# Attention with two group norms and four convolution sweeps: last norm table, projections and dummy products around the second image's keys

**Profiler page.** How to read it: one execution, slowest core, us unless ns; L and a number is a source line. 1 busy time by engine, 2 the same in 40 slices (tenths; PEclk the granted TensorE clock), 3 DMA queues, 4 the chain that set the end, 5 groups by cost and what they waited for, 6 DMA issues and landing times.

```text
span 415.2 us, 13028 instructions; the slowest of 8 cores (413.5 to 415.2 us)
## 1 busy us (share of the span) xinstructions
PE 391.7 (94%) x5480; PEld 311.7 (75%) x5480; DVE 309.6 (75%) x874; ACT 155.4 (37%) x325; POOL 187.6 (45%) x166
## 2 busy tenths in 40 slices
PE   8976879999999999999999998999999989999997
PEld 3555666776777777767777663889999989999996
DVE  3989375868977977878888996666666666666675
ACT  1863345755655665656545586600000000000000
POOL 8400027886789899859959101022211101114332
PEclk9998569999999999999999999999999999999999
DMA  7348791341242331231210001300000000000111
GB/s 192 127 126 241 187 225 54 90 127 41 90 111 59 90 103 40 66 102 41 65 40 2 2 2 24 151 4 3 4 4 2 3 4 3 2 4 3 44 54 75
DMA packets 14341, 27.04 MB, mean 65 GB/s; under 512 B 1690, under 2 KB 10090, under 8 KB 14154
## 3 DMA queue, kind: packets, MB, share of 16 engines
q1 hardware_dynamic: 14246, 26.19, 21.6%
q10 hardware_dynamic: 36, 0.02, 0.0%
HBM read 16.78 MB, written 9.31 MB: 63 GB/s over the span
## 4 chain that ended last, share of the span: by engine, by line
PE 79%; DVE 15%; issue 3%; ACT 2%; DVEq 0%; ACTq 0%
PE ps_t L1220 14%; PE ps_t L1017 11%; PE ps_m L1220 11%; PE ps_o L1220 10%; PE ps_m L1003 10%; PE ps_o L1145 9%; DVE row_max L805 5%; PE ps_o L1042 2%; PE ps_o L1049 2%; PE ps_o L1162 2%; DVE sums L518 1%; DVE parts L822 1%; DVE stats L799 1%; DVE recip L882 1%; PE ps_k L1077 1%
## 5 line engine op out<-in xcount | busy, mean ns | idle before, releaser
L805 DVE TENSOR_REDUCE row_max<-ps_m 128x1 f32<-128x512 f32 x208 | 123.1, 636 | 40.6 <-PE ps_m L1003 40.3
L706 ACT ACTIVATE probs<-ps_t 128x512 f32<-128x512 f32 x177 | 96.6, 595 | 65.9 <-PE ps_t L1017 65.6
L518 POOL TENSOR_TENSOR sums<-probs 128x1024 f32<-128x1024 f32 x23 | 54.6, 2376 | 88.2 <-ACT probs L706 88.2
L1003 PE MATMUL ps_m<-kstack,qstack 96*128 96x256 f32 x384 | 85.2, 303 | 3.4 <-DVE row_max L805 3.4
L518 POOL TENSOR_TENSOR sums<-sums,probs 128x1024 f32<-128x1024 f32 x36 | 85.5, 2376 | 6.2 <-ACT probs L706 1.4
L1017 PE MATMUL ps_t<-qstack,kstack 98*128 98x256 f32 x354 | 80.3, 310 | 4.2 <-DVE norm L794 2.5
L1017 PEld LDWEIGHTS ps_t<-qstack,kstack 98*128 98x128 f32 x354 | 55.7, 194 | 23.9 <-issue 15.5
L1003 PEld LDWEIGHTS ps_m<-kstack,qstack 96*128 96x128 f32 x384 | 63.0, 199 | 7.9 <-DVE row_max L805 5.4
L612 POOL COPY state<-before 128x104 f32<-128x104 f32 x44 | 12.1, 274 | 104.9 <-DVE before L967 104.9
L1145 PE MATMUL ps_o<-probs,v 128*32 128x256 f32 x768 | 52.2, 388 | 0.0
L1220 PE MATMUL ps_o<-before,w_pairs 128*64 128x91 f32 x960 | 47.7, 241 | 0.0
(11 more groups left out here) (144 smaller groups left out, 464.9 us busy)
## 6 DMA issues: line engine op xcount, KB each, us to landing
parts_of_k_and_q<-parts SPq DMA_DIRECT2D x29, 256.0 KB, 3.2
kstack<-parts_of_k_and_q SPq DMA_DIRECT2D x17, 256.0 KB, 3.6
qstack<-parts_of_k_and_q SPq DMA_DIRECT2D x12, 256.0 KB, 3.1
kstack<-parts_of_k_and_q SPq DMA_DIRECT2D x17, 128.0 KB, 3.5
x_all<-x_dram SPq DMA_DIRECT2D x4, 512.0 KB, 8.0
w_later<-sweep_dram SPq DMA_DIRECT2D x1, 1728.0 KB, 8.0
qstack<-parts_of_k_and_q SPq DMA_DIRECT2D x12, 128.0 KB, 2.8
out_dram<-out_cols SPq DMA_DIRECT2D x3, 416.0 KB, 2.4
```

Source lines behind the costliest of these rows:

```text
L518: engine.tensor_tensor(sums[:, place, :], first, probs[:, tile % P_RING, :], ALU.add).then_inc(s_add[adder], 1)
L706: nc.scalar.activation(probs[:, n % P_RING, 512 * half:512 * half + 512], score_bank(2 * n + half)[0][:, :], ACT.Exp, scale=SCALE).then_in ...
L805: vec.tensor_reduce(row_max[:, p % 2, w, half:half + 1], ps_m[m % M_RING][:, 0:n * L], AX.X, ALU.max).then_inc(s_mr, 1)
L1003: last = mm(ps_m[m % M_RING][:, L * k:L * k + L], qstack[0:PARTS, p % Q_RING, h, 128 * qt:128 * qt + 128], kstack[0:PARTS, PLACE[j], h, :] ...
```

**Timings so far.**

| | us |
|---|---|
| median of 3 runs (lowest to highest) | 417.68 (417.22 to 419.78) |
| profiled execution, its own time | 416.97 |
| its span on the slowest core (all cores) | 415.2 (413.5 to 415.2) |
| TensorE busy in the span | 391.7 (94%) |
| VectorE busy | 309.6 (75%) |
| ScalarE busy | 155.4 (37%) |
| GpSimd busy | 187.6 (45%) |

**Reference program.**

```python
def _gn(v, G=32, eps=1e-5):            # group norm, 4 channels a group, no weights
    g = v.reshape(B_, G, C_ // G, H_, W_)
    m, s = mean(g, (2, 3, 4)), var(g, (2, 3, 4))
    return ((g - m) / sqrt(s + eps)).reshape(v.shape)

def _L0_conv_ref(x, w_in, b_in, w_out, b_out):   # x: (104, 128, 16, 16), 26 images a sample, 4 heads
    q = xt @ wq.T + bq                           # 256 positions of each image
    kv = xt[:, idx].reshape(B, T, Kn * L, c)     # the 3 or 4 neighbouring images
    k, v = kv @ wk.T + bk, kv @ wv.T + bv
    scores = einsum('btqhd,btkhd->bthqk', qh, kh) / sqrt(dh) + key_bias
    out = einsum('bthqk,btkhd->btqhd', softmax(scores), vh)
    return out @ w_out.T + b_out

def _L1_conv_ref(x, w_down, w_up, w_right, w_left):
    ...                                          # four sweeps: new = cur + relu(conv1d(prev, w))

x = x + _L0_conv_ref(_gn(x), ...)
x = x + _L1_conv_ref(_gn(x), ...)
```

**Patch.** Three things are changed at the start of the attention.

- Projections are grouped by need. A job was one image (its keys and query together where it has both); now a job is a listed set of parts of several images: the keys of images 4 and 5 together, then of 6 and 7, and five projections of queries and keys (query 5, key 10, queries 7, 8 and 10) go to slots 1, 2 and 5. Banks, slots of the hi and lo parts, and the order in which parts are written and read back are changed with them.
- The third norm table: the statistics of its nine images are all taken in slot -5 (four of them were spread over slots -12 to -9), its first average on TensorE comes after the first image's max product at the beginning of slot -4, its stages lie in slots -5, -4, -3 and -2 (before: -5, -4, -3 and -1), and those of -4 to -2 come on VectorE ahead of the slot's row maxima.
- In slot -4, between the max product and that average, TensorE makes nine dummy products of 128x128 by 128x512.

```diff
@@ -105,46 +105,51 @@
 URGENT = NEEDS[0] + 1
-BY_SLOT = max(KEYS[1]) + 1
...
 STACKS = [(QUERY[0], 1)] + [(j, 0) for j in KEYS[0]]
-K_JOB = [j not in KEYS[0] for j in range(N)]
-Q_JOB = [j in QUERY and j != QUERY[0] for j in range(N)]
-JOBS = [j for j in range(N) if K_JOB[j] or Q_JOB[j]]
...
-def jobs_until(j):
-    return sum(m <= j for m in JOBS)
-PREP_SLOT = [None] * BY_SLOT + [-12, -10, -5, -4, 5, 13, 21, 29, 37, 45, 53, 61, 69]
-AT = {s: j for j, s in enumerate(PREP_SLOT) if s is not None}
-EARLY = sum(s is None or s < 0 for s in PREP_SLOT)
-LO_AT = {s + 3: j for s, j in AT.items()}
+KEY, ASKED = range(2)
+JOBS = [((KEY, 0),), ((ASKED, 2),), ((KEY, 4), (KEY, 5)), ((KEY, 6), (KEY, 7)), ((ASKED, 6), (KEY, 8)),
+        ((ASKED, 4), (KEY, 9)), ((ASKED, 5), (KEY, 10)), ((ASKED, 7), (ASKED, 8)), ((ASKED, 10),)]
+EARLY = 11
+EARLY_JOBS = len(JOBS)
+JOBS += [((KEY, j), (ASKED, j)) if j in QUERY else ((KEY, j),) for j in range(EARLY, N)]
+JOB_OF = {part: n for n, job in enumerate(JOBS) for part in job}
+K_JOB = [(KEY, j) in JOB_OF for j in range(N)]
+Q_JOB = [(ASKED, j) in JOB_OF for j in range(N)]
...
+JOB_SLOT = {-12: 4, -5: 5, 1: 6, 2: 7, 5: 8}
+HI_SLOT = {-11: 4, -4: 5, 2: 6, 3: 7, 6: 8}
+LO_SLOT = {0: 5, 3: 6, 4: 7, 7: 8}
+G_SLOT = {-12: 8, -9: 9, -8: 10}
+PREP_SLOT = {j: 5 + 8 * (j - EARLY) for j in range(EARLY, N)}
+for _j, _s in PREP_SLOT.items():
+    G_SLOT[_s], JOB_SLOT[_s + 1], HI_SLOT[_s + 2], LO_SLOT[_s + 3] = _j, *[EARLY_JOBS + _j - EARLY] * 3
 VALUE_SLOT = {-12: 0, -11: 1, -10: 2, -9: 3, -8: 4, -7: 5, -6: 6, -5: 7, -3: 8, -2: 9, -1: 10}
-VALUE_SLOT.update({s + 4: j for s, j in AT.items() if j >= EARLY})
+VALUE_SLOT.update({s + 4: j for j, s in PREP_SLOT.items()})
 COPY_SLOT = {s + 1: j for s, j in VALUE_SLOT.items()}
...
-K_WRITE_SLOT = [-40, None, None, None, -38, -37, -35, -31, -29, 0, 1] + [s + 4 for s in PREP_SLOT[EARLY:]]
-Q_WRITE_SLOT = [None, None, -39, None, -25, -1, -30, 3, 2, None, 3] + [s + 4 for s in PREP_SLOT[EARLY:]]
-STACK_SLOT = [-37, None, None, None, -34, -33, -32, -28, -1, 3, 6] + [s + 9 for s in PREP_SLOT[EARLY:]]
-QUERY_SLOT = [None, -36, -27, -24] + [max(8 * p - 22, Q_WRITE_SLOT[QUERY[p]] + 5) for p in range(4, OWN)]
...
+_late = [PREP_SLOT[j] for j in range(EARLY, N)]
+K_WRITE_SLOT = [-40, None, None, None, -37, -36, -35, -30, -28, 0, 3] + [s + 4 for s in _late]
+Q_WRITE_SLOT = [None, None, -38, None, 0, 4, -29, 5, 5, None, 7] + [s + 4 for s in _late]
+STACK_SLOT = [-39, None, None, None, -33, -32, -31, -26, -25, 3, 6] + [s + 9 for s in _late]
+QUERY_SLOT = [None, -34, -27, 4] + [max(8 * p - 22, Q_WRITE_SLOT[QUERY[p]] + 5) for p in range(4, OWN)]
...
 TABLES = [slice(0, URGENT), slice(URGENT, EARLY), slice(EARLY, N)]
-LAST_STAGES = {-5: 0, -4: 1, -3: 2, -1: 3}
-LAST_ROOT_SLOT = -2
+LAST_STAGES = {-5: 0, -4: 1, -3: 2, -2: 3}
+LAST_ROOT_SLOT = -3
 TABLE_OF = [1 + t for j in range(N) for t, images in enumerate(TABLES) if images.start <= j < images.stop]
-STATISTICS = {-12: range(11, 12), -11: range(12, 13), -10: range(13, 14), -9: range(14, 15), -5: range(15, N)}
...
 INVERT_AT, DIVIDE_AT, PROJECT_AT, Y_AT, Y_STATISTICS_AT = (11, 12), 13, 14, 15, 16
 UNIT_SLOT = -7
@@ -159,14 +164,14 @@
 MAX_AT = 5
...
 ACT_ROWS = 2
 PLACE, BEFORE = [], []
 _busy = []
 for _j in range(N):
-    _free = [k for k, m in enumerate(_busy) if PREP_SLOT[_j] is not None and 8 * LAST_USE[m] + 10 < PREP_SLOT[_j]]
+    _free = [k for k, m in enumerate(_busy) if _j >= EARLY and 8 * LAST_USE[m] + 10 < PREP_SLOT[_j]]
     _k = _free[0] if _free else len(_busy)
     BEFORE.append(_busy[_k] if _free else None)
     _busy[_k:_k + 1] = [_j]
@@ -175,6 +180,7 @@
 P_RING, S_RING, Q_RING, G_RING, PARTS_RING, M_RING = 6, 2, 4, 4, 8, 3
 WARM_UP = (4, (1, 2))
+WARM_WAIT = 9
 WARM_LAST = (1, 1, 1, 2)
@@ -396,7 +402,7 @@
             return ps_k if which >= Y_TABLE else ps_t[0] if which == 2 else ps_m[M_RING - 1]
         def g_of(j):
-            return probs[:, j // HEADS, L * (j % HEADS):L * (j % HEADS) + L] if j < EARLY else g[:, j % G_RING, :]
+            return probs[:, P_RING - 3 + j // HEADS, L * (j % HEADS):L * (j % HEADS) + L] if j < EARLY - 1 else g[:, j % G_RING, :]
         def stack_bank(u):
             return (ps_t + ps_m)[u % 4]
@@ -429,14 +435,9 @@
         def units_until(p):
             return UNIT0[p + 1]
-        def kq_bank(j):
-            if j < URGENT or j == EARLY - 1:
-                return ps_o[1] if j == QUERY[1] else ps_o[0]
-            return ps_t[j % 2] if j < EARLY else ps_k
-        def jobs_before(j):
-            return max([jobs_until(m) for m in JOBS if m < j and kq_bank(m) is kq_bank(j)], default=0)
+        def kq_bank(n):
+            first, second, a, b = ps_o[0], ps_o[1], ps_t[0], ps_t[1]
+            return (first, second, first, a, b, first, ps_k, second, second)[n] if n < EARLY_JOBS else ps_k
         def v_bank(j):
             return ps_o[1] if j < EARLY and (j % 2 == (j < EARLY - 3)) else ps_k
@@ -533,7 +534,7 @@
                 for first, slots, written in ((0, K_WRITE_SLOT, s_wr), (2, Q_WRITE_SLOT, s_wq)):
                     for j in range(N):
                         if s == slots[j] and (K_JOB, Q_JOB)[first // 2][j]:
-                            sp.wait_ge(s_lo, jobs_until(j))
+                            sp.wait_ge(s_lo, JOB_OF[first // 2, j] + 1)
                             sp.dma_start(parts_dram[j, first:first + 2].rearrange("k c l -> c k l"),
                                          parts[:, j % PARTS_RING, first:first + 2, :].bitcast(F32)
                                          ).then_inc(written[j], 16)
@@ -656,15 +657,13 @@
                                                 bias=stack_bias(n, h, slice(0, PARTS)))
                 last.then_inc(s_sh, 1)
-            def hi_parts(j):
-                act.wait_ge(s_kq, jobs_until(j))
-                if j >= PARTS_RING:
-                    if K_JOB[j - PARTS_RING]:
-                        act.wait_ge(s_wr[j - PARTS_RING], 16)
-                    if Q_JOB[j - PARTS_RING]:
-                        act.wait_ge(s_wq[j - PARTS_RING], 16)
-                for k, bias in [(0, B_K)] * K_JOB[j] + [(1, B_Q)] * Q_JOB[j]:
-                    last = nc.scalar.activation(parts[:, j % PARTS_RING, 2 * k, :], kq_bank(j)[:, L * k:L * k + L],
+            def hi_parts(n):
+                act.wait_ge(s_kq, n + 1)
+                for at, (kind, j) in enumerate(JOBS[n]):
+                    if (kind, j - PARTS_RING) in JOB_OF:
+                        act.wait_ge((s_wr, s_wq)[kind][j - PARTS_RING], 16)
+                    bias = (B_K, B_Q)[kind]
+                    last = nc.scalar.activation(parts[:, j % PARTS_RING, 2 * kind, :], kq_bank(n)[:, L * at:L * at + L],
                                                 ACT.Identity, bias=cst[:, bias:bias + 1])
                 last.then_inc(s_hi, 1)
@@ -679,19 +678,18 @@
             square_root(1, TABLES[1])
             stacked_hi(4)
             stacked_hi(5)
-            hi_parts(QUERY[1])
+            hi_parts(1)
             make_g(4)
+            make_g(5)
             stacked_hi(6)
+            make_g(6)
             stacked_hi(7)
-            make_g(5)
-            make_g(6)
-            hi_parts(4)
-            hi_parts(5)
-            hi_parts(6)
+            make_g(7)
+            hi_parts(2)
+            hi_parts(3)
             for s in range(FIRST_SLOT, LAST_SLOT):
                 i, r = divmod(s, 8)
-                if s == LAST_ROOT_SLOT:
-                    square_root(2, TABLES[2])
+                if s == -1:
                     nc.scalar.activation(table_in[:, 1:2], table_in[:, 0:1], ACT.Exp)
                 if live(i) and r < 2 * len(KEYS[i]):
@@ -715,10 +713,12 @@
                     act.wait_ge(s_mc, p + 1)
                     act.dma_start(stacked_max(p), max_rows[:, p % 2, :].bitcast(F32)).then_inc(s_mk[p % 2], 16)
-                if s in AT:
-                    make_g(AT[s])
-                if s - 2 in AT:
-                    hi_parts(AT[s - 2])
+                if s == LAST_ROOT_SLOT:
+                    square_root(2, TABLES[2])
+                if s in G_SLOT:
+                    make_g(G_SLOT[s])
+                if s in HI_SLOT:
+                    hi_parts(HI_SLOT[s])
                 if s in COPY_SLOT:
                     j = COPY_SLOT[s]
                     act.wait_ge(s_vp, j + 1)
@@ -816,12 +816,13 @@
                                                     ALU.add, ALU.subtract)
                 last.then_inc(s_sl, 1)
-            def lo_parts(j):
-                dve.wait_ge(s_hi, jobs_until(j))
-                for k, bias in [(0, B_K)] * K_JOB[j] + [(1, B_Q)] * Q_JOB[j]:
+            def lo_parts(n):
+                dve.wait_ge(s_hi, n + 1)
+                for at, (kind, j) in enumerate(JOBS[n]):
+                    bias = (B_K, B_Q)[kind]
                     last = vec.scalar_tensor_tensor(
-                        parts[:, j % PARTS_RING, 2 * k + 1, :], kq_bank(j)[:, L * k:L * k + L], cst[:, bias:bias + 1],
```

(108 more changed lines are left out.)

**Forecast.** It took the serial stretch of some 17 us from the first image's last row maximum to the first exponentiated score as the bound. Sum: 417.7 - 6.2 (earlier first score) - 2 (full clock) + 2.1 (projections), or 411.5 us; range 407.5 to 415.5.

**Outcome.** Change in run time: -0.9%.

| | before | after |
|---|---|---|
| median | 417.71 us | 414.34 us |
| ratio after to before, 95% interval | | 0.991 (0.9883 to 0.9937) |
| profiled execution, its own time | 416.97 us | 414.08 us |
| its span on the slowest core | 415.2 us | 412.3 us |
| spans of the eight cores | 413.5 to 415.2 us | 407.7 to 412.3 us |

The change makes the kernel 3.4 us faster, 0.9%. The time lies in the stated range (407.5 to 415.5), but the gain is about half of the 6.2 us that were forecast, and just under the 1% that had a chance of 0.76.

What follows compares the result with a forecast made beforehand.

Steps and rivals of the forecast that it cites:

- the 6.2 us that were forecast: Start of the second image's scores: first score near 49.7 us instead of 55.95, 6.2 us earlier.
- the 1% that had a chance of 0.76: Whole kernel: faster by over 1%, chance 0.76; within 1% 0.19, slower by over 1% 0.05.
- the step that failed: From first score to end: the 6.2 us won at the first score come off the kernel's time in full.
- That step: First image on VectorE: fewer statistics and lo parts, earlier keys; it ends at about 34.5 us instead of 38.5.
- The dummies' length: TensorE before the second image's row scores: nine dummy products at 0.85 us, 7.7 us, from about 35.5 to 43.2.
- no earlier than before: Second image's row scores after the dummies: they begin near 43.5 us, no earlier than in the kernel before.
- part of the dummies was pure delay: Milder counter-case at the dummies: keys there by 40 us; counted as already in the sum, no chance of its own.
- Its rival: Clock falls while dummies run: about 15 us instead of 7.7, row scores near 51, 420 us; no separate chance given.
- The first score: After row scores near 43.5 us: eight maxima 5.2 us, table steps about 1.6, first score near 49.7.
- Two terms that cancel: Behind the first score: scores at full clock give about 2 us; five projections at 0.43 us cost 2.1.

**Why the prediction was right in its direction and half right in its size.**

**The main cause.** The 3.4 us come from the new order at the start of the attention, and not from the dummy products. Without the dummies the changed kernel took 411.45 us against 417.7 to 418.1 of the kernel before (ratio 0.983, interval 0.979 to 0.987): the order alone is worth 1.7%. It brings the first exponentiated score forward from between 55.1 and 55.95 us, depending on the core, to between 44.5 and 46.1. The nine dummies give about 3 us of that back, as they hold TensorE until 42.5 us while the second image's keys are there at 39.1. With four dummies the kernel took 410.9 us. The rest of what the earlier start had won is lost behind the first score, where a transfer of 8 KB lands late and costs the slowest core 4.6 us; the step that failed, below, tells of it.

**What the order does.** The prediction said that the first image would end at 34.5 us on VectorE instead of 38.5; it ended at 33.7. That step was right. Of the order's parts one was undone alone: with the last stage of the third norm table put back behind the last maxima the changed kernel took 417.6 us, ratio 0.998 against 0.991, about 3 us more. TensorE then stood 1.86 us for the table, only 1.2 us were lost directly, and TensorE's granted clock on the slowest core was 0.57 from 49 to 57 us, against 1.00 there in the changed kernel. The stage from the second image's first row scores to the first score fell from 12.7 us (43.29 to 55.95) to 5.6 (42.58 to 48.16). The clock is little of that: without dummies, at a clock of 0.53 to 0.64, the stage took 6.4 us. In the kernel before, TensorE made three projections between these row scores, at half clock (core 3); in the changed kernel none lies there:

```profile
46.53 1.20 PE L1077 MATMUL ps_t<-probs,cst 128*128 128x256 f32 x2
...
49.23 1.06 PE L1077 MATMUL ps_o<-probs,cst 128*128 128x256 f32 x2
...
50.08 1.06 PE L1079 MATMUL ps_o<-probs,cst 128*128 128x256 f32 x2
```

That these are a large part of the 7 us is argued from the rows and not shown. How the rest is shared between the grouped projections and the statistics moved out of the first image was not tried.

**The dummies' length, right; their worth, wrong.** The prediction put nine products at 0.85 us each, 7.7 us, ending at 43.2, and took the row scores to begin at 43.5, "no earlier than before". They took 8.0 us in the trace, and the row scores began at 42.6. The price was luck in its reading: the line it was read from gives 847 ns for one instruction, of which a product has two, and the fourteen there took 9.8 us; it is the projection's 0.43 us, for half the columns, that gives 0.86. The prediction allowed that the keys were there by 40 us, so that part of the dummies was pure delay, and left it at that, as in the sum already. That delay was 3.5 us (39.1 against 42.6), as large as the whole measured gain.

**Its rival did not happen.** The dummies at half clock, 15 us instead of 7.7 and a time of 420 us, were the strongest way to the other side. The granted clock was 1.00 on all cores from 38 to 46 us.

**The first score, a little too late.** It was forecast at 49.7 us and came at 48.16. The sum put all eight maxima of the second image (5.2 us) in front of it; its terms as written, 43.5, 5.2 and 1.6, even give 50.3 and not 49.7. TensorE runs ahead of VectorE by the three banks of row scores, so the last maxima were still being taken (until 49.2) when the first score was issued.

**Two terms that cancel.** Full clock for the scores (2 us less) and five projections behind the first score (2.1 us more) were to cancel. From the first score to the end of the span the kernel before needed 359.3 us on its slowest core, and the changed kernel 359.5 on the core where nothing waited anew. The sum of the two is right; neither was measured by itself. (With these two terms the forecast adds up to 411.6 and not 411.5.)

**The step that failed: what the earlier start runs into.** The prediction took every microsecond won at the first score through to the end. The change brings forward the moment at which the second image's row maxima, 8 KB from ScalarE's queue, must be beside its query: from 68 us, when the DMA engines were 15% busy and the transfer had landed 2.9 us after its issue at the latest, to 60 us, in the middle of the burst in which the parts of keys and queries are written and stacked (share 1.05 from 60 to 63 us). The transfer took 5.12 us on the slowest core, TensorE stood 1.66 us, and then the clock was at 0.54 for 7 us. From its first score to the end that core took 4.6 us more than the core on which no score waited, and the time is that of the slowest core. Two cores that waited 1.9 and 1.3 us and kept the full clock lost just that, 1.9 and 1.3 us. Two runs of the changed kernel with fewer transfers in that burst settle it. With the 576 KB of sweep weights put off nothing changed (414.7 us). With four writes of query parts of 256 KB put off as well, no clock fell, the spans drew together to 407.3 to 408.8 us, and the kernel took 410.5 us. Which of the four writes matter, and whether they do it without the weights, was not tried. The 410.5 us lie 1 us below the forecast of 411.5, and the first score came at 47.9 to 49.2 us there, 0.5 to 1.8 us earlier than forecast.

Four dummies and the put-off writes together were not tried either. With four dummies, and with none, every core still waited for the transfer, 1.2 to 2.7 us. An estimate: first scores at 43.7 to 45.0 us, and the 359.4 to 359.8 us that the kernel with the put-off writes needed from there to the end, give spans of 403 to 405 us, against 404.4 to 409.2 with four dummies alone.

The Trainium skill says in "DMA: Bandwidth & Descriptors", section "Issuing engines are not separate DMA queues", that transfers started by different engines end up on the same 16 DMA engines and interleave there. The trace agrees: the 8 KB were issued from ScalarE's own queue, the burst from SyncE's, and they took 5.12 us all the same.

**Where the clock matters and where not.** With no dummies the second image's first row scores ran at a clock of 0.53 to 0.64 (38 to 46 us) for almost nothing, because VectorE was busy 4.86 of 5 us and set the pace. With four dummies the clock was 1.00 in that stretch and the time the same within the intervals (ratio 0.983 in both). In the kernel before, four dummies in TensorE's idle time alone gained 2.5 us (ratio 0.994); VectorE there still stood 1.7 to 2.2 us for TensorE before three of its maxima, so that TensorE set the pace. The Trainium skill, in "TensorE: Matmul & The Clock Gate", section "What's actually happening", puts it so that the default state is throttled and activity releases the throttle. The rows agree in direction: each fall shown here comes behind a stretch with TensorE idle, 3.3 us for the statistics, 1.86 us for the table, 1.66 us for the transfer; but a stretch of 1.87 us on another core had none behind it.

**What to carry to other kernels.**

When a stage is pulled forward, list the small transfers on the path behind it, and ask what the DMA engines will be doing at their new time; a transfer of 8 KB behind a burst cost the slowest core 4.6 of the 7.8 us that the earlier start had won. Fill a wait with dummy products only up to the moment at which the awaited data land, and find that moment by a run without them; and hold the clock only where TensorE sets the pace. On many cores read the spread of the spans first: the gain here was 5.1 to 7.4 us on six of the eight cores and 2.9 from slowest to slowest, so the question was what that core met.

**What the runs showed of the hardware that was not expected.**

- A short wait can cost more than twice its length. A wait of 1.66 us on TensorE was followed by a granted clock of 0.54 for 7 us, and cost that core 4.6 us; one of 1.86 us was followed by 0.57 for 8 us. It is not certain to: on core 5 of the changed kernel a wait of 1.87 us for the same transfer was followed by no fall (mean clock 1.00 from 57 to 75 us, span 409.2). What decides between the two was not found.
- In the changed kernel a transfer of 8 KB took 3.5 to 5.6 us to land while the 16 DMA engines were full (share 1.03 to 1.19 from 60 to 63 us), and differed by up to 2 us between cores that did the same work.
- The clock can fall late: without the dummies it was still 1.00 on the slowest core from 35 to 38 us, where TensorE did nothing, and 0.53 from 41 to 46, where it was busy all the time. On four other cores it fell within the idle time (0.77 to 0.87 from 35 to 38 us).
